# Graph attention on one core: the first heads' row factors spread by one-hot matmuls, and a reordered prologue

**Profile.** How to read it: one execution, slowest core, us unless ns; L and a number is a source line. 1 busy time by engine, 2 the same in 40 slices (tenths; PEclk the granted TensorE clock), 3 DMA queues, 4 the chain that set the end, 5 groups by cost and what they waited for, 6 DMA issues and landing times.

```text
span 615.7 us, 12244 instructions
## 1 busy us (share of the span) xinstructions
PE 594.9 (97%) x4498; PEld 525.4 (85%) x4498; DVE 539.9 (88%) x1208; ACT 325.9 (53%) x1131; POOL 50.4 (8%) x53
## 2 busy tenths in 40 slices
PE   7779999999999999999999999999999999999994
PEld 5378888989889898988989888898988889898994
DVE  1598798998989899898989989898998989899696
ACT  1226537656463645656365563756546473655533
POOL 0201002020100202010020200102020010100001
PEclk9989999999999999999999999999999999999997
DMA  7729203434044243403326240433424033040001
GB/s 205 198 44 322 72 5 66 155 52 152 21 89 173 47 156 68 155 19 67 123 52 223 53 153 20 87 121 53 155 44 158 24 67 122 19 154 2 19 1 35
DMA packets 33612, 57.70 MB, mean 94 GB/s; under 512 B 1544, under 2 KB 26376, under 8 KB 31504
## 3 DMA queue, kind: packets, MB, share of 16 engines
q1 hardware_dynamic: 24816, 48.26, 23.4%
q0 software_dynamic: 8448, 8.39, 9.4%
q10 hardware_dynamic: 288, 0.27, 0.1%
HBM read 60.04 MB, written 5.26 MB: 106 GB/s over the span
## 4 chain that ended last, share of the span: by engine, by line
PE 94%; DVE 3%; ACT 1%; DMA 1%; issue 0%; POOL 0%; POOLq 0%; DVEq 0%
PE ps_head L550 73%; PE ps_proj L525 18%; DVE W L662 2%; PE ps_proj L438 1%; PE ps_misc L502 1%; DMA small<-in_small 1%; ACT G L348 1%; PE ps_head L446 0%; PE ps_rows L465 0%; ACT z L358 0%; PE ps_head L452 0%; PE ps_rows L459 0%; DVE v_sum L749 0%; PE ps_misc L493 0%; DVE acc L801 0%
## 5 line engine op out<-in xcount | busy, mean ns | idle before, releaser
L550 PEld LDWEIGHTS ps_head<-G,W 128*128 128x128 f32 x4096 | 471.1, 193 | 39.5 <-issue 34.6
L550 PE MATMUL ps_head<-G,W 128*128 128x129 f32 x4096 | 474.0, 276 | 6.5 <-ACT z L358 3.8
L662 DVE SCALAR_TENSOR_TENSOR W<-C_bc,cols,adj 128x512 f32<-128x512 f32 x480 | 343.2, 777 | 0.0
L358 ACT ACTIVATE z<-ps_head,row_inv 128x128 f32<-128x128 f32 x508 | 144.8, 368 | 262.2 <-DVE row_inv L680 262.2
L348 ACT ACTIVATE G<-ps_proj,cols 128x128 f32<-128x128 f32 x480 | 131.1, 411 | 0.2 <-PE ps_proj L525 0.2
L525 PE MATMUL ps_proj<-V,xT 128*128 128x512 f32 x256 | 120.8, 594 | 1.2 <-ACT G L348 1.2
L691 DVE TENSOR_TENSOR acc<-z,acc 128x512 f32<-128x512 f32 x111 | 75.8, 683 | 0.6 <-ACT z L358 0.6
L525 PEld LDWEIGHTS ps_proj<-V,xT 128*128 128x128 f32 x256 | 43.7, 191 | 34.3 <-issue 31.1
L677 DVE TENSOR_SCALAR row_sum<-ps_head 128x4 f32<-128x4 f32 x127 | 20.0, 157 | 42.2 <-PE ps_head L550 42.0
L291 POOL TENSOR_TENSOR rstd<-var_eps,small 128x4 f32<-128x4 f32 x15 | 15.4, 1029 | 500.5 <-DVE var_eps L722 500.5
L680 DVE RECIPROCAL row_inv<-row_sum 128x4 f32<-128x4 f32 x127 | 22.6, 178 | 4.4
(11 more groups left out here) (68 smaller groups left out, 95.5 us busy)
## 6 DMA issues: line engine op xcount, KB each, us to landing
C_bc<-rows_dram SPq DMA_DIRECT2D x15, 1536.0 KB, 8.8
adj<-in_adjT POOLq DMA_DIRECT2D x16, 512.0 KB, 5.9
C_bc<-rows_dram SPq DMA_DIRECT2D x15, 512.0 KB, 5.1
x_in<-in_x SPq DMA_DIRECT2D x16, 256.0 KB, 2.8
out<-result SPq DMA_DIRECT2D x15, 256.0 KB, 2.5
xT<-in_xT SPq DMA_DIRECT2D x3, 1024.0 KB, 10.9
C_bc<-first_dram SPq DMA_DIRECT2D x1, 1536.0 KB, 7.6
rows_dram<-rows SPq DMA_DIRECT2D x4, 256.0 KB
```

The source lines that it names most:

```text
L358: a = act.activation(z[h % 2][:, ic, :], head_out(h, slice(0, D))[:, ic // 2, ic % 2, :], ACT.Copy, scale=row_inv[h % 2][:, ic:ic + 1])
L550: m = pe.matmul(ps_head[h % 2][:, ic // 2, o:o + COLS], W[n % NP][:, jc, ic * P:(ic + 1) * P], G[b % 2][:, jc, h, :], start=jc == 0, stop= ...
L662: dve.scalar_tensor_tensor(out=W[n % NP][:, jc, :], in0=C_bc[b % 2][:, h, :], scalar=t_cols[:, jc, h:h + 1], in1=adj[b % 3][:, jc, :], op0 ...
```

**Old kernel.**

| What | Value |
|---|---|
| time, median of 3 | 616.89 us (616.37 to 617.18) |
| profiled execution, own time | 617.61 us |
| its span in the profile | 615.7 us |
| TensorE matmul busy | 594.9 us (97%) |
| VectorE busy | 539.9 us (88%) |
| ScalarE busy | 325.9 us (53%) |
| GpSimd busy | 50.4 us (8%) |
| chain that ended last, TensorE's share | 94% |
| TensorE busy from 60 to 600 us | 540.0 of 540.0 us |
| granted clock, 28.2 to 34.5 us and 42.0 to 47.5 us | 0.73 and 0.69 |

**Task.**

```python
feat_proj = (feats @ fc_w + fc_b).reshape(bs, n, HEADS, dim).transpose(0, 2, 1, 3)
q = feat_proj @ q_w + q_b
k = feat_proj @ k_w + k_b
logits = q + jnp.swapaxes(k, -1, -2)
masked = logits + (1.0 - adj_mat[:, None]) * NEG
masked = jax.nn.leaky_relu(masked, negative_slope=0.01)
attn = jax.nn.softmax(masked, axis=-1)
out = attn @ feat_proj
out = out.transpose(0, 2, 1, 3).reshape(bs, n, HEADS * dim)
out = out @ fp_w + fp_b + feats
return jax.nn.sigmoid(out)
...
x = _layernorm(x + _L0_gnn_ref(x, adj, ...), axis=-1)
```

**Change tried.**

- The rows of batch 0 come ahead of the folded weights on TensorE; their row weights leave PSUM in one copy.
- For heads 0 and 1 of batch 0, a matmul with a one-hot column of the identity spreads a row of the row factors over all partitions into PSUM, and VectorE reads it from there. The transfers through DRAM bring heads 2 and 3, then 4 to 7.
- Head 0's matmuls start chunk by chunk among projections 0 to 3; projections 4 to 7 follow between heads 0, 1 and 2. VectorE copies projection 0 alone, ScalarE the others. The output constant comes behind the second chunk, the next rows behind head 0.
- The sum of V goes from VectorE to GpSimd, in three steps. The loads of the output weights and of the matrices change queues, and the first adjacency load waits for the small constants only; these now hold the 32x32 identity and picking matrix too.
- The mean for rows without neighbours is added behind head 5 instead of 6, but for batch 0; its product in batch 0 comes behind head 5 instead of 4.

```diff
-    MEAN_AFTER = 6
+    EARLY = 2
...
+        def mean_after(b):
+            return 6 if b == 0 else 5
+
         def acc_steps(b, h):
 
-            return STEPS * b + h + 1 + (h > MEAN_AFTER)
+            return STEPS * b + h + 1 + (h > mean_after(b))
...
+                if b == 0:
+                    heads = slice(EARLY, EARLY + FIRST) if part == 0 else slice(EARLY + FIRST, H)
+                else:
+                    heads = slice(0, FIRST) if part == 0 else slice(FIRST, H)
...
-            pool.wait_ge(s_xT0, 16)
+            pool.wait_ge(s_small, 16)
             load_adj(0)
+            pool.wait_ge(s_v[0], 1)
+            pool.wait_ge(s_v[1], 1)
+            pool.tensor_tensor(v_part[:], V[:, 0:HALF, :], V[:, HALF:H, :], ALU.add).then_inc(s_vsum, 1)
+            pool.wait_ge(s_vsum, 1)
+            pool.tensor_tensor(v_part[:, 0:2, :], v_part[:, 0:2, :], v_part[:, 2:4, :], ALU.add).then_inc(s_vsum, 1)
+            pool.wait_ge(s_vsum, 2)
+            pool.tensor_tensor(v_sum[:], v_part[:, 0, :], v_part[:, 1, :], ALU.add).then_inc(s_vsum, 1)
+            pool.wait_ge(s_C[0][1], 16)
+            load_adj(1)
             pool.wait_ge(s_const, 1)
             residual(0)
-            pool.wait_ge(s_C[0][1], 16)
-            load_adj(1)
...
@@ -376,9 +397,9 @@
 
             act.wait_ge(s_v_ps, 1)
             act.activation(V[:, 0:HALF, :], ps_head[0][:, 0, :].rearrange("p (h d) -> p h d", h=HALF),
-                           ACT.Copy).then_inc(s_v, 1)
+                           ACT.Copy).then_inc(s_v[0], 1)
             exp_rows(0)
-            for u in range(0, UNITS, 2):
+            for u in range(1, NC):
                 copy_proj(0, u)
             for b in range(BATCHES):
...
+                        if h in (0, 1):
+                            copy_proj(0, NC + 2 * h)
+                            copy_proj(0, NC + 2 * h + 1)
+                        if h == 1:
                             exp_rows(1)
-                        if h in (1, 2):
-                            sum_x(2 * (h - 1))
-                            sum_x(2 * (h - 1) + 1)
                         if h == 2:
+                            sum_x(0)
+                            sum_x(1)
                             copy_cols(0)
-                        if h == 5:
+                        if h in (3, 4):
+                            sum_x(h - 1)
+                        if h == 6:
                             copy_mean(0)
                     if b % GROUP == 1 and group < GROUPS:
...
+            def spread_first(h):
+                if h == 1:
+                    pe.wait_ge(s_cols, 1)
+                pe.matmul((ps_rows, ps_misc)[h][:], ident_lane[:, h:h + 1].broadcast_to([LANE, P]), first_rows[:],
+                          start=True, stop=True).then_inc(s_C_ps, 1)
...
                 pe.wait_ge(s_rmax, 1)
-                pe.wait_ge(s_mats, 16)
-                pe.matmul(ps_misc[0:LANE, 0:1], pick_max[0:LANE, 0:LANE], row_max[0][0:LANE, :], start=True,
+                pe.matmul(ps_misc[0:LANE, 0:1], pick_lane, row_max[0][0:LANE, :], start=True,
                           stop=True).then_inc(s_bias_ps, 1)
...
+                if group == 0:
+                    pe.wait_ge(s_mats, 16)
+                    pe.wait_ge(s_w, EARLY * NC)
+                else:
...
+            def block_of(n, ic, jc):
+                o = (ic % 2) * COLS
+                return pe.matmul(ps_head[n % 2][:, ic // 2, o:o + COLS], W[n % NP][:, jc, ic * P:(ic + 1) * P],
+                                 G[(n // H) % 2][:, jc, n % H, :], start=jc == 0, stop=jc == NC - 1)
+
+
+            def first_head_chunk(jc):
+                if jc == 0:
+                    pe.wait_ge(s_v[1], 1)
+                    pe.wait_ge(s_gcol, 1)
+                    pe.wait_ge(s_proj_v, 1)
+                else:
+                    pe.wait_ge(s_proj_a, units_by_scalar(0, jc))
+                pe.wait_ge(s_w, jc + 1)
+                for ic in (0, 2):
+                    block_of(0, ic, jc)
+
+            def first_head_rest():
+                for ic in (1, 3):
+                    for jc in range(NC):
+                        m = block_of(0, ic, jc)
+                m.then_inc(s_head, 1)
 
...
 
             row_weights()
+            first_rows_of()
             folded_weights(0)
-            first_rows_of()
+            first_bias()
             folded_weights(1)
-            first_bias()
-            output_constant()
+            proj(0, 0)
             first_columns()
-            for u in range(UNITS):
-                proj(0, u)
-            rows_of(0)
+            spread_first(0)
+            proj(0, 1)
+            spread_first(1)
+            for jc in range(NC):
+                first_head_chunk(jc)
+                if jc < NC - 2:
+                    proj(0, jc + 2)
+                if jc == 1:
+                    output_constant()
+            first_head_rest()
             for b in range(BATCHES):
                 group = b // GROUP + 1
                 for h in range(H):
-                    head(b, h)
+                    if b > 0 or h > 0:
+                        head(b, h)
                     if b == 0:
                         if h == 0:
+                            rows_of(0)
+                        if h == 1:
                             bias(0)
+                        if h in (0, 1):
+                            proj(0, NC + 2 * h)
+                            proj(0, NC + 2 * h + 1)
                         if h == 2:
                             columns(0)
-                        if h == 4:
+                        if h == 5:
                             mean(0)
                     if b % GROUP == 1 and group < GROUPS:
                         if h == 0:
...
-                v = ps_proj[0][:, 0:2 * H].rearrange("p (h t) -> p t h", t=2)
-                dve.tensor_copy(w_rows[:, 0:H], v[:, 0, :])
-                dve.tensor_copy(w_rows[:, K_ROW:K_ROW + H], v[:, 1, :])
-                dve.tensor_copy(w_rows[:, B_ROW:B_ROW + H], v[:, 1, :]).then_inc(s_wrows, 1)
+                dve.tensor_copy(w_rows[:, 0:B_ROW + H].rearrange("p (t h) -> p t h", t=3),
+                                ps_proj[0][:, 0:3 * H].rearrange("p (h t) -> p t h", t=3)).then_inc(s_wrows, 1)
 
...
-                if h in (0, FIRST):
+                early = b == 0 and h < EARLY
+                if early:
+                    dve.wait_ge(s_C_ps, h + 1)
+                elif b == 0 and h in (EARLY, EARLY + FIRST):
+                    dve.wait_ge(s_C[0][h // FIRST - 1], 16)
+                elif b > 0 and h in (0, FIRST):
                     dve.wait_ge(s_C[b % 2][h // FIRST], 16 * (b // 2 + 1))
                 if n >= NP:
                     dve.wait_ge(s_head, n - NP + 1)
+                C = (ps_rows, ps_misc)[h][:] if early else C_bc[b % 2][:, h, :]
                 for jc in range(NC):
-                    dve.scalar_tensor_tensor(out=W[n % NP][:, jc, :], in0=C_bc[b % 2][:, h, :],
+                    dve.scalar_tensor_tensor(out=W[n % NP][:, jc, :], in0=C,
                                              scalar=t_cols[:, jc, h:h + 1], in1=adj[b % 3][:, jc, :], op0=ALU.max,
                                              op1=ALU.mult).then_inc(s_w, 1)
...
             clamp_rows(0)
             dve.wait_ge(s_cols_ps, 1)
             dve.tensor_copy(first_cols[:], ps_misc[:, P:2 * P].rearrange("p (c r) -> p c r", c=NC)).then_inc(s_cols, 1)
+            sum_column(0)
+            copy_first_proj()
+            for h in range(AHEAD):
+                weights(0, h)
             dve.wait_ge(s_mats, 16)
             dve.wait_ge(s_const_ps, 1)
             dve.tensor_tensor(out_const[:], ps_head[1][:, 0, 0:D], fpb, ALU.add).then_inc(s_const, 1)
-            sum_column(0)
-            for u in range(1, UNITS, 2):
-                copy_first_proj(u)
-            weights(0, 0)
-            max_rows(1)
-            for h in range(1, AHEAD):
-                weights(0, h)
-            dve.wait_ge(s_v, 2)
-            dve.tensor_reduce(v_sum[:], V[:].rearrange("p h d -> p d h"), AX.X, ALU.add).then_inc(s_vsum, 1)
             for b in range(BATCHES):
                 group = b // GROUP + 1
                 for h in range(H):
-                    if b == LAST and h < H - 1:
+                    first = b == 0 and h == 0
+                    if first or (b == LAST and h < H - 1):
                         invert_sums(b, h)
                     if h + AHEAD < H:
                         weights(b, h + AHEAD)
...
-                    if b == 0 and h == 1:
-                        clamp_rows(1)
+                    if b == 0:
+                        if h == 0:
+                            max_rows(1)
+                        if h == 1:
+                            bias_rows(1)
+                        if h == 2:
+                            clamp_rows(1)
                     if b % GROUP == 1 and group < GROUPS:
...
-                    if b < LAST:
+                    if b < LAST and not first:
```

(123 more changed lines are left out.)

**Predicted.** TensorE was taken to bound the kernel, without a break after about 42 us. 616.9 - 9.3 (prologue) - 0.6 (tail) = 607.0, plus 0.3 for waits of finer interleaving, gave 607.3 us, between 604.3 and 610.3.

**Outcome.** The kernel now needs 1.4% less time.

The changed kernel takes 608.21 us (607.80 to 608.53) against 617.03 us: 0.9857 of the time, 95% interval 0.984 to 0.9874. The profiled execution spans 606.6 us instead of 615.7.

The account below looks back on a forecast made before the run.

Parts of the forecast that it names:

- the tail: End of kernel: neighbourless rows (1.14 us) moved ahead of the last full add fill the wait for ScalarE, saving about 0.6 us.
- The early first chunk: Batch 0: VectorE sums the column (0.18), copies one projection (0.69), starts weights near 16.7 us, nearly 9 us sooner.
- the wait of 3.76 us for head 0's scaling: TensorE, ahead of head 2 of batch 0: this 3.76 us wait was to go.
- the slow head 2: TensorE, batch 0, behind the wait for head 0's scaling: head 2's slow 5.48 us was to go.
- the prologue: TensorE's work up to head 4 of batch 0, laid end to end: head 4 starts near 43.9, not 53.28; 9.3 us kept.
- waits for the row exponentials: TensorE, before head 4 of batch 0: about 1 us of waits counted in the end-to-end sum.
- The strongest counter-case: First heads: denser hand-offs of head 0 leave TensorE gaps, clock stays low, chunks wait; about 619 us; slower given 0.03.

**Why the prediction was right, and where its sum was off.**

**The main cause.** TensorE has no pause after the first heads, so the kernel is shorter by what head 4 of batch 0 starts sooner (8.56 us) plus a little of the tail (0.50). Head 4 starts sooner because VectorE begins to make weights 8.81 us earlier (16.67 instead of 25.48). The row factors of heads 0 and 1 no longer go through DRAM but are spread over the partitions by one matmul each; with the way through DRAM put back alone the kernel took 613.12 us, 4.9 us longer, and head 4 came 5.61 us later (5.40 without what differed before the edit acted). This is the largest single part by the medians; the next, head 0's matmuls among the projections, is worth 3.2, and the intervals of the two overlap.

**The early first chunk.** The forecast put it near 16.7; it came at 16.67. It rests on two things: the spread by matmuls, and VectorE copying one projection instead of four, with the rest on ScalarE. In the kernel before, the first chunk waited for the last of those copies, not for the transfer, which was issued at 16.40 and had taken about 4.3 us. So the spread without the moved copies should have brought little; that is read from the trace of the kernel before, and no run shows it. What follows the first chunk counts too: with the spread and the moved copies kept, but all eight projections ahead of head 0, the time was 611.4 us instead of 608.21.

**Idle stretches cost twice.** The forecast said that the wait of 3.76 us for head 0's scaling goes, and with it the slow head 2. Both went. How far the clock alone explains the gain was tested in the old kernel, with TensorE kept busy by extra projections: head 4 came 1.93 us sooner (1.0 by the medians), head 2 taking 3.84 instead of 5.48 us, and the granted clock was 1.00 from 16 to 53 us. That is under a quarter of 8.56. The clock also fits the cost of the way through DRAM, which was more than the 4.35 us by which it delayed the first chunk: in that run the granted clock was 0.61 after 5.2 us without work, and head 0 took 11.09 us from the first chunk to its end instead of 9.13.

**VectorE's order.** Inverting head 0's sums ahead of head 3's weights, with the sum of V on GpSimd, made on the old kernel a gain of 2.98 us at head 4 (614.42 us). What it is worth in the changed kernel wasn't tried. This is no addend: 5.61 for the spread, 1.59 for the projections and 2.98 for the order make 10.2, more than the 8.56 of all together. The parts overlap, and a sum of single effects isn't a breakdown.

**The mis-sized terms.** In all 607.3 us was forecast and 608.21 measured. The forecast counted 9.3 us for the prologue and got 8.56. About half of the miss is head 0, which ended at 25.8 instead of 25.4; TensorE had no wait there from 15.3 us on, so its work was longer than estimated, and which piece was isn't known. The other half lies behind it, and head 4 started at 44.72 instead of 43.9. The trace with GpSimd's add held back shows the pieces without a wait between them: the four projections took 3.73 us where 3.4 was counted, and a product for the row bias (0.12) was left out of the sum.

**A wait that came by luck.** The forecast also counted about 1 us of waits for the row exponentials, and 0.99 came, but what made the rows late is nothing that it names. One chunk of head 3 took 1.99 us instead of 0.74 while GpSimd added x_const for batch 1, and that delayed the next group's rows, which pass through VectorE and ScalarE behind it. With that add held back, the four chunks took 2.71 us instead of 3.95, TensorE didn't wait, and head 4 started at 43.24 (606.63 us). So the term had the right size by luck, without its cause, and the wait could be removed.

**The tail.** 0.6 us was forecast, 0.50 came: the addition of the neighbourless rows fills VectorE's wait of 0.61 us for ScalarE, but a pause of 0.1 us (596.83 to 596.94) now stands between it and the last full add. This was read in the two traces and not tried alone.

**What brought nothing by itself.** The rows of batch 0 are computed about 1.9 us sooner, but their clamp starts at 14.58 instead of 14.47: VectorE first copies half of V, for which it waits until 13.97. What the rows' new place is worth otherwise wasn't tried.

**The strongest counter-case** of the forecast was that finer hand-offs leave TensorE in gaps at a low clock. The granted clock was 1.00 in each stretch from 16 to 53 us, so it didn't happen.

**What to carry to other kernels.**

When one engine runs without a pause from some point on, ask which start releases the run up to that point, and clear every wait ahead of it together: here a matmul of about 1 us for each head replaced a store and a load that took 5.6 us (1.48 and 4.16), and by the trace of the kernel before the weights would still have waited for the projection copies, had these stayed on VectorE. When two variants differ by a microsecond or two, compare their medians and look where their traces part: here single executions differed by up to 0.8 us before any edit acted. A pause of some microseconds on TensorE should be priced with the slow matmuls behind it. And before an instruction is put on GpSimd, look at what VectorE reads in the same microseconds.

**What the runs showed of the hardware.**

GpSimd's additions in SBUF held up VectorE's instructions. A weight chunk with both tensors in SBUF took 1.99 us in the kernel after and up to 2.64 in the kernel before, against 0.74 alone, and with the add moved behind the next rows none up to 34 us took longer than 0.75, while one beside its new place took 1.26. The chunks that read the row factors from PSUM took 0.734 each, though the last step of the sum of V (17.00 to 17.46) lay under the first of them. The Trainium skill, "SBUF — State Buffer", section "Who interferes with whom", says that a VectorE instruction with two SBUF inputs contends with a GpSimd instruction that reads SBUF, and one with at most one such input, outside the two-port modes, doesn't; the traces agree. On the old kernel with VectorE's order changed, the clamp of the rows took 1.38 instead of 0.41 us under the first addition of V. That instruction has one input in SBUF, and why it was held up isn't separated by a run.

How long the first head behind a pause of TensorE took, against 3.57 us without one, depended on the pause: 3.84 us behind 0.60 and behind 1.51 us idle, 5.48 behind 3.76 (granted clock 0.69) and 6.80 behind 4.92, where the granted clock was 0.54, close to the lower level of 1.2 GHz. The Trainium skill, "TensorE: Matmul & The Clock Gate", section "What's actually happening", has the clock fall to that level when the array is idle and rise with sustained work, and these rows agree.
